# Last attention: in the first five units every full maxima matmul is issued twice into the same bank

### What does this kernel compute?

```python
scores = jnp.einsum('bhqd,bhkd->bhqk', q, k) * scale
mask = jnp.triu(jnp.ones((T, T), dtype=bool), k=1)
scores = jnp.where(mask[None, None], jnp.float32(-1000000000.0), scores)
attn = jax.nn.softmax(scores, axis=-1)
out = jnp.einsum('bhqk,bhkd->bhqd', attn, v)
```

### What does the change do?

The loop around the maxima matmul issues it two times for full pieces (`n == GN`, 512 columns) of the units below `TWICE`, which is the number of groups, five: all units of the first half of the heads. Both write the same columns of the same bank from the same operands, and both start a new accumulation, so the second overwrites the first with the same numbers. The first always stops its accumulation; the mask, on the diagonal, still follows the second. Waits and signals are the same.

```diff
         AHEAD, LAG, PARTS = 5, 2, 4
+        TWICE = NI
...
-                    ins = nc.tensor.matmul(bank[:, b, a * n * P:(a + 1) * n * P], Q[at:at + ROWS, r, j * P:(j + 1) * P],
-                                           K[at:at + ROWS, r, m0 * P:(m0 + n) * P], start=True, stop=not diag)
+                    for again in (True, False) if u < TWICE and n == GN else (False,):
+                        ins = nc.tensor.matmul(bank[:, b, a * n * P:(a + 1) * n * P], Q[at:at + ROWS, r, j * P:(j + 1) * P],
+                                               K[at:at + ROWS, r, m0 * P:(m0 + n) * P], start=True, stop=again or not diag)
                     if diag:
                         ins = nc.tensor.matmul(bank[:, b, ((a + 1) * n - 1) * P:(a + 1) * n * P], k.cstb("ident"), k.cstb("mask"),
                                                start=False, stop=True)
```

### What does the profiler show before the change?

The page is one execution under the profiler, slowest core; times in us unless marked ns, Lnnn a source line. Parts: engine busy times, 40 slices in busy tenths (PEclk is TensorE's granted clock), DMA queues, the critical chain, the costliest instruction groups (busy, mean ns, idle before and its releaser), DMA issues. The chain is left out here.

```text
span 10800.3 us, 120794 instructions
## 1 busy us (share of the span) xinstructions
PE 7892.1 (73%) x43454; PEld 3746.8 (35%) x43454; DVE 7047.2 (65%) x12925; ACT 4516.0 (42%) x7182; POOL 2500.0 (23%) x1384
## 2 busy tenths in 40 slices
PE   5777777796777777697777778697777778696720
PEld 2352325323352325323352325323353225323520
DVE  6757586676867686676866586676866686672111
ACT  3443544363433544354434544354434544353200
POOL 3400142003500152003500052102500052101046
PEclk9987899788987899788987899788987899788965
DMA  2010000100010000100010000100010000101222
GB/s 68 1 45 1 19 0 1 45 1 18 0 45 1 17 3 1 45 1 18 0 45 1 13 3 1 45 1 13 0 45 1 11 1 1 45 1 30 65 77 80
DMA packets 167775, 218.39 MB, mean 20 GB/s; under 512 B 42307, under 2 KB 134510, under 8 KB 163728
## 3 DMA queue, kind: packets, MB, share of 16 engines
q1 hardware_dynamic: 147600, 179.87, 6.2%
q0 software_dynamic: 19584, 30.78, 1.0%
HBM read 116.32 MB, written 101.74 MB: 20 GB/s over the span
## 5 line engine op out<-in xcount | busy, mean ns | idle before, releaser
L1666 DVE TENSOR_REDUCE l_attention_mx<-bank 128x1 f32<-128x512 f32 (+3 forms) x2880 | 1765.6, 658 | 648.1 <-PE bank L1520 337.6
L1618 ACT ACTIVATE l_attention_pr<-bank 128x1024 f32<-128x1024 f32 (+3 forms) x1856 | 1414.6, 798 | 1086.8 <-PE bank L1542 589.5
L669 POOL TENSOR_TENSOR l_scan_hc<-l_scan_state,l_scan_cbc 128x960 f32<-128x960 f32 (+1 forms) x640 | 1368.8, 2139 | 1250.9 <-DVE l_scan_state L656 1242.4
L1520 PE MATMUL bank<-l_attention_K,l_attention_Q 48*128 48x512 f16 (+3 forms) x3200 | 1109.7, 414 | 61.2 <-DVE l_attention_mx L1666 46.8
L601 PE MATMUL bank<-l_scan_hc,cf 128*128 128x480 f32 (+1 forms) x2560 | 1139.0, 565 | 13.2 <-POOL l_scan_hc L669 13.2
L656 DVE TENSOR_TENSOR_SCAN l_scan_state<-bank,l_scan_end,l_scan_u 128x480 f32<-128x480 f32 (+1 forms) x1024 | 1133.2, 1147 | 0.0
L1538 PE MATMUL bank<-l_attention_Q,l_attention_K 51*128 51x512 f16 (+3 forms) x3712 | 822.8, 354 | 50.2 <-DMA l_attention_Q<-l_attention_rows 35.8
L1553 PE MATMUL bank<-l_attention_pr,l_attention_V 128*32 128x512 f32 (+3 forms) x7424 | 856.5, 537 | 0.0
L640 DVE TENSOR_TENSOR l_scan_u<-xc,bank 128x960 f32<-128x960 f32 (+1 forms) x640 | 695.9, 1087 | 202.6 <-PE bank L583 202.6
L484 POOL MEMSET gpad<- 128x2500 f32 x8 | 17.5, 2182 | 2979.8 <-POOLq L123 2979.8
L907 PEld LDWEIGHTS bank<-l_attention_V,l_attention_pr 128*128 128x128 f32 x5184 | 688.0, 193 | 53.9 <-ACT l_attention_pr L945 3.2
(11 more groups left out here) (343 smaller groups left out, 12455.2 us busy)
## 6 DMA issues: line engine op xcount, KB each, us to landing
dram_parts<-l_attention_hl SPq DMA_DIRECT2D x64, 576.0 KB, 11.0
l_attention_Q<-dram_parts SPq DMA_DIRECT2D x48, 576.0 KB, 7.7
l_attention_K<-dram_parts SPq DMA_DIRECT2D x48, 576.0 KB, 8.0
dram_buf<-A SPq DMA_DIRECT2D x10, 1152.0 KB, 13.5
l_expert_xe<-dram_buf SPq DMA_DIRECT2D x48, 240.0 KB, 3.3
dram_eo<-l_expert_o SPq DMA_DIRECT2D x48, 240.0 KB, 2.8
X<-in_x SPq DMA_DIRECT2D x16, 576.0 KB, 7.3
dram_t<-X SPq DMA_DIRECT2D x8, 1152.0 KB
```

The lines of the kernel that those rows point to most:

```text
L669: nc.gpsimd.tensor_tensor(hc[:, s % (LAG + 1), :, 0:w], state[:, s % LONG, :, 0:w], mid(cbc[:, s % RING, 0:w], NH2), ALU.mult).then_inc(z. ...
L1520: ins = nc.tensor.matmul(bank[:, b, a * n * P:(a + 1) * n * P], Q[at:at + ROWS, r, j * P:(j + 1) * P], K[at:at + ROWS, r, m0 * P:(m0 + n) ...
L1618: nc.scalar.activation(pr[:, at:at + 2, c0:c0 + w], bank[:, 2 * (e % 2):2 * (e % 2) + 2, c0:c0 + w], ACT.Exp).then_inc(z.p_rdy, 1)
L1666: nc.vector.tensor_reduce(mx[:, units[u][0], h0:h0 + 2 * nh - 1:2, j, m0 // GN], bank[:, first_bank((what, x)), 0:nh * n * P].rearrange("p ...
```

### How fast was the old version?

| | us |
|---|---|
| median of 3 runs | 10803.44 |
| lowest, highest | 10800.29, 10816.79 |
| profiled execution's own time | 10801.93 |
| its span | 10800.3 |
| TensorE matmul busy | 7892.1 (73%) |
| VectorE busy | 7047.2 (65%) |
| ScalarE busy | 4516.0 (42%) |
| GpSimd busy | 2500.0 (23%) |

### Faster or slower?

Change in run time: +1.3%.

| | before | with the change |
|---|---|---|
| median, us (4 runs each) | 10810.12 | 10958.02 |
| lowest, highest | 10800.29, 10826.71 | 10945.09, 10963.26 |
| ratio to before, 95% interval | | 1.0133 (1.0116 to 1.0151) |
| span of the profiled execution | 10800.3 | 10955.8 |
| mean granted clock | 0.851 | 0.850 |

What follows compares the result with a forecast made beforehand. It took TensorE to bound the last attention at half clock and VectorE at full clock. Copies filling waits would lift the clock, saving 8 us per image, 64 us in all: 10738 us, range 10650 to 10870.

Steps and rivals of the forecast that it cites:

- What bounds: Last attention, 2120 to 2243 us: TensorE bounds at half clock, VectorE (90% busy) at full clock, TensorE waiting 750.9 us.
- The count and price of the copies: Last attention: 144 added matmuls per image, 1,152 in all, at 212 ns: 31 us per image at full clock.
- That the copies would raise the clock: Last attention: copies fill TensorE's waits for VectorE, so the clock rises earlier after 2140 and falls less often.
- The sum: Last attention: 8 us off each image, 64 us in all, giving about 10738 us.
- 110 us instead of 123: One image's stretch 2120 to 2243: TensorE 93 us, VectorE 94, plus fixed wait and imperfect overlap, if clock stayed up.
- the way to slower: Last attention: clock not lifted, some 100 copies at 0.42 us, half hidden: plus 21 us per image; slower 0.24.

### Why was the prediction wrong?

It forecast 10738 us, in a range of 10650 to 10870; the kernel took 10958.02 us.

**The main cause.** The copies are work for TensorE in a stage that TensorE bounds, and they do not bring its clock up. In the profiled executions the last attention became 158 us longer. Its first half, from the first maxima matmul of an image to the transpose of the sixth unit's maxima, holds all the copies and lost 172 us. Of these, 99.5 us lie in front of the transpose of the third unit's maxima, where the clock is at half nearly throughout in both kernels: 64 copies per image at 0.19 us. Behind it 72.9 us are lost, with 248 us at half clock instead of 249: 80 copies per image at 0.11 us. The rest of the stage, its second half, gives 15 us back, having 34 us less at half clock. Moved to the second half of the heads, where the clock is full, the same 144 copies cost 0.11 us each, and the kernel took 10910.36 us. With only the 60 copies of units one to three it took 10923.63 us, and the part in front of the third transpose lost 94 us. With copies of 128 instead of 512 columns the work cost about 6 us per image instead of 17, both taken at equal time at half clock.

**What bounds: right for the half-clock stretches, wrong for the others.** The prediction said that TensorE bounds at half clock and VectorE at full clock, from VectorE's 90% there, and that TensorE's 750.9 us of waits for the reduction were room. In the very stretch that it read (2195 to 2222 us of the trace before), TensorE was as busy as VectorE (24.31 and 24.43 of 27 us). And most of the 750.9 us are waits of the weight loads (704.1 us), which overlap matmuls. The time in which no matmul ran was 134.9 us in the eight first halves together, and the copies took in only 39 us of it. With the change, 28 copies in the fifth unit's window, at full clock, made 30.4 us of 27.3.

**The count and price of the copies: right.** There were 1,152 more matmuls, the shortest 212 ns. What hid most of their time was not the waits. Matmuls of different heads run side by side: four in 1.04 us at half clock, where a pair of a 128-row and a 48-row matmul takes 1.08. So two copies often take the time of one.

**That the copies would raise the clock: this step failed.** The prediction read the short waits before a fall (TensorE busy 2.24 of 3 us, then the clock from 1.00 to 0.60) as the cause, and expected that a fuller TensorE would let the clock rise earlier and fall less often. It did fall less often, 20 times in the eight first halves instead of 32. But the first stretch at half clock lasted 55 to 130 us, against 72 to 96 before, and the time at half clock grew from 823 to 915 us. In the second image the clock stayed at 0.50 through 42.8 us in which TensorE had no gap at all by the profile. The trace before had shown the like: 20.55 of 21 us busy at 0.51. The Trainium skill ("TensorE: Matmul & The Clock Gate", section "What's actually happening") says that the clock is set by how busy the engine has been; this trace does not bear that out if busy is read as the profile's busy time.

**The sum.** The prediction took 8 us off each image for a clock that would be up more; the first half became 21.6 us longer per image. Its 110 us instead of 123 counted TensorE's work as if the clock were full in stretches that ran at half. Without the rise the same sum has only the copies left, and that is the way to slower that the prediction named: some 100 copies at half speed, half of their time hidden, 21 us per image and 10970 us. The mechanism was that one. That the size fits so well is partly luck: 64 copies cost 12.4 us and the other 80 cost 9.1, and overlap hid more than waits did.

**What is open.** What sets the clock is not shown. Time at half clock in the first halves was 823 us without copies. With copies of 48 rows it was 659 us at 128 columns and 915 us at 512; with copies of 128 rows it was 1328 us at 128 columns and 700 us at 512, and with three of these it was 212 us (one run). Neither more rows nor more columns lower it steadily. So it stays open why 48-row copies of 128 columns made the kernel 0.38% faster than before (10776.45 us). One reading is that the full copies push the dense matmuls, above all the products with V, further apart in time; it was only argued, and no run isolates it. The clock also differs between images of one kernel with the same work (89 to 137 us in the changed one), so differences in its total of some tens of us per kernel should not be read closely.

### What carries over to other kernels?

Filling TensorE's waits with repeated work pays only if it brings the clock up by more than the work costs. Before adding any, look for a stretch where the engine is already full and still at half clock: here there was one of 21 us, and the copies did not help. To price extra matmuls, compare stretches that run at the same clock in both kernels; here a copy cost 0.19 us at half clock and 0.11 us where the clock was mostly full. A full VectorE is no proof that TensorE has room, and neither are long waits of its weight loads: look at the time in which no matmul runs. A filler that spans all rows also takes away what used to run beside it.

### What was not expected of the hardware?

- With the change, TensorE stays at half clock through 42.8 us of unbroken 48- and 51-row matmuls mixed with some of 128 rows. With 128-row copies of 128 columns put between them, the time at half clock is 215 us or more in four of eight images.
- A copy of 128 columns over 128 rows cost more than one of 512 columns over 48 (11151.36 against 10958.02 us), of which the larger part is clock: 1328 us at half clock against 915, at 0.39 to 0.41 us each 160 to 170 us.
- Copies of 128 columns over 48 rows made the kernel 0.38% faster (10776.45 us, ratio 0.9962, 0.9949 to 0.9974), although they only add work; the time at half clock in the first halves fell from 823 to 659 us.
